# The last maps in eight groups on one engine, new places for scratch and activations, and later additions

## The chip, the cores and the metric

One of the cores of a Trainium2 chip runs the whole program. The metric is the device time of one execution in microseconds (us). Before the change the median of three runs is 831.09 us (830.81 to 831.51).

## What is computed

Thirty-two images of 64 channels and 16 by 16 pixels go through two gated convolution layers, and then, as 256 tokens of 64 channels per image, through four layers with a residual sum each:

```python
x = x + L0_conv(_gn(x))            # one gate from channel maxima and means
x = x + L1_conv(_gn(x))            # three gates (cw, hc, hw), mixed by a softmax per image and channel
t = _to_tokens(x)
t = t + L2_attn(_ln_t(t), ...)     # gated mean over a window of 16 tokens
t = t + L2_ffn(_ln_t(t), ...)      # 8 experts, the best 2 of each token, exact gelu, hidden width 256
t = t + L3_attn(_ln_t(t), ...)     # causal softmax mean over the first axis (the images), per token place
t = t + L3_ffn(_ln_t(t), ...)      # 8 experts again
x = _from_tokens(t, x)
```

The running attention of the fourth line carries a maximum, a sum and a numerator from image to image, so the images have to come in order.

## The kernel before

All tiles lie in the on-chip memory. X, xn and gxn are [128, 16, 256]: two images with their channels fill the 128 partitions, so there are 16 **pairs** of images with 256 pixels each. The program is written by hand for each engine, with semaphores between them; each engine works through its own list in order.

**Prelude (lines 1002 to 1155).** VectorE takes statistics, TensorE runs the small convolutions as band matrices, ScalarE makes the gates. The expert weights come from DMA into wsf; ScalarE rounds them to wsh, and GpSimd forms the rest wsl = wsf - wsh in two pieces, `first` (2048 columns, L439) and `rest` (2320 columns, L451). L439 stands between GpSimd's share of the first layer (L432, L434) and the power for the second norm (L441); L451 stands behind four steps of column sums (L447). On VectorE, L1052 and L1054 apply the first gate, L1071 takes maxima, and L1076 scales the first eight pairs to xn. TensorE transposes four pairs of xn at a time from there (L772). The prelude ends with the gates gcw and ghc, weighted (L1153, L1154; its count is "ahc").

**Last maps (`last_maps`).** The output of the second layer is X plus xn times (gcw over rows + ghc over columns) plus the third branch gxn times its weight. It is formed in four groups of four pairs: an addition (L1161), a product (L1163), a sum into X (L1167), each of 1024 columns, and one final step per pair (L1170). GpSimd does addition and product for groups 2 and 3 (L455, L457) while VectorE does them for 0 and 1. TensorE then transposes two pairs at a time into the memory bank that later holds the experts' hidden sums (L818), and ScalarE copies them to the token tile T (L586). T is a block of 256 columns for each pair.

**Slots.** The rest is a pipeline over the 16 pairs, in alternating slots A k and B k, k from -2 up; `pipeline` writes the first and last slots out and loops over k = 4 to 13. Each slot has up to five tasks, handled by all engines in the same order: `main`, the eight experts of one pair (first matmuls L829/L830, gelu L600, second matmuls L871, a scaling by the router's weight L1210, GpSimd's additions of the four parts L469); `att`, an attention (l2 in B, l3 in A); `prep`, norm and router choice for the next experts; `fin`, the end of an expert sum; and `tail`, the end of an attention. A slot A k with k from 0 to 15 has a main; B k has one from k = 2. So main 0 runs in A0, main 1 in A1, main 2 in A2, main 3 in B2, and B0 and B1 have none.

What the slots do around the change, on VectorE in order: `norm_apply` (L1259), in A `window_mean` and `window_add` (L1399 to L1407), in B `sums` (L1449 to L1453: running sums of the causal attention), `multiply(0)` (L1210), in B `numerators` (L1460) and `causal_out` (L1467, and L1469, which adds the result to the tokens), `low_half` for the attention and for the router (L1270), `project_sum` (L1344, L1346), `multiply(1)`, the router's choice (L1313 to L1332), `score` (L1356), `multiply(2)`, the statistics of the next norms (L1229 to L1250), in B the gate product (L1390) that TensorE's window sums (L936 to L938) read, and `multiply(3)`. TensorE runs main's first matmuls `mm1(0)` and `mm1(1)` at a slot's start, then in A the window sums.

GpSimd forms the power for the next norm (L477), the norm's bias (L482) and three additions of L469 for each main. The third, `add(main, 2)`, waits only until the next slot's `norm_apply` is over. The addition for `fin` comes first in each slot; its sum is transposed by TensorE in `end_sum` (L890).

The last maps are placed by hand: LAST_MAPS names the slot before which TensorE and ScalarE take a group; VectorE takes group 0 before A-2, group 1 in B-2, group 2 before A-1 and group 3 in B-1. All of T is filled before main 0, whose first matmuls wait for the last copy (L846). Slot scratch (wx, wtmp, rt, cph, ctmp, wb, prod) lies in X, other scratch in gxn, and the gelu results hid in xn; these tiles are free by then.

## Time and profile before

| | before |
|---|---|
| median of three runs | 831.09 us |
| the profiled execution | 832.64 us |
| its span on the core | 830.8 us |
| TensorE matmuls busy | 716.4 us (86%) |
| VectorE busy | 626.4 us (75%) |
| ScalarE busy | 529.6 us (64%) |
| GpSimd busy | 289.9 us (35%) |
| chain that ended last: TensorE, VectorE, issue, ScalarE | 50%, 29%, 11%, 8% |
| mean granted clock of TensorE | 0.921 |

The profile shows one execution. PE is TensorE's matmuls, PEld its weight loads, DVE VectorE, ACT ScalarE, POOL GpSimd. Times are microseconds from the start of the span unless they are marked ns. L1052 is line 1052 of the kernel before. A row of the timeline has start, length, engine, line, operation, output and inputs, their shapes and how many instructions are merged; in brackets stands how long the engine was idle before and what ended that. A busy share is an average over stages, so the stages are read one by one.

### The profile page before, as it was taken

The numbers are of one execution on the slowest core, as the hardware profiler recorded it, in microseconds if no ns is written. First come the engines' busy times: TensorE is split into PE (matmuls) and PEld (weight loads), VectorE is DVE, ScalarE is ACT, GpSimd is POOL, SyncE is SP. The second block draws the span as 40 slices with busy tenths as digits, with TensorE's granted clock in tenths as the row PEclk, the third lists the DMA queues.
The fourth block names the chain that finished last, engine by engine and source line by source line (L and its number), as shares of the span: only waits on it lengthen the run. The fifth ranks groups of instructions, "written<-read, shape, count | busy, mean of one in ns | idle before, by whom it ended". The sixth has DMA issues, their size and how long they took to land.

```text
span 830.8 us, 14104 instructions
## 1 busy us (share of the span) xinstructions
PE 716.4 (86%) x3266; PEld 431.5 (52%) x3266; DVE 626.4 (75%) x2196; ACT 529.6 (64%) x1107; POOL 289.9 (35%) x424
## 2 busy tenths in 40 slices
PE   3568813688599999999999999999999999999676
PEld 3468612444455555555555555555555555554443
DVE  6489578556878888787878888888888788866541
ACT  0022101556387878887788788888888887786554
POOL 4444050232233333333434343434333333333131
PEclk8768955599799999999999999999999999999889
DMA  8900000000000000000000000000000000000000
GB/s 193 217 0 1 1 0 0 0 1 0 1 0 1 7 1 8 1 6 0 6 0 6 0 6 6 0 6 0 6 0 6 0 6 1 6 1 7 7 7 7
DMA packets 10240, 10.97 MB, mean 13 GB/s; under 512 B 6304, under 2 KB 8992, under 8 KB 10016
## 3 DMA queue, kind: packets, MB, share of 16 engines
q1 hardware_dynamic: 9840, 9.63, 4.9%
q10 hardware_dynamic: 368, 0.97, 0.5%
q8 instruction: 13, 0.21, 0.1%
q14 instruction: 19, 0.16, 0.1%
HBM read 8.50 MB, written 2.10 MB: 13 GB/s over the span
## 4 chain that ended last, share of the span: by engine, by line
PE 50%; DVE 29%; issue 11%; ACT 8%; POOL 1%; DVEq 1%; DMA 1%; ACTq 0%; POOLq 0%
PE ps L871 18%; PE ps L829 10%; PE ps L830 8%; ACT gxn L638 3%; DVE ts_l L1270 2%; PE ps L925 2%; PE ps L736 2%; PE ps L862 2%; ACT xn L600 2%; PE ps L948 2%; DVE nst_B L1229 2%; ACT ts_l L631 1%; PE ps L772 1%; DVE gxn L1259 1%; DVE X L1210 1%
## 5 line engine op out<-in xcount | busy, mean ns | idle before, releaser
L600 ACT ACTIVATE xn<-ps,b1s 128x512 f32<-128x512 f32 x512 | 330.4, 689 | 100.0 <-PE ps L830 98.0
L871 PE MATMUL ps<-xn,w 128*64 128x512 f32 x1024 | 248.0, 605 | 2.6 <-DVE X L1210 2.6
L829 PE MATMUL ps<-ts_f,wsx 128*128 128x512 f32 x512 | 220.4, 430 | 3.6 <-ACT T L586 3.0
L830 PE MATMUL ps<-ts_f,wsx 128*128 128x512 f32 x512 | 206.8, 404 | 0.0
L829 PEld LDWEIGHTS ps<-ts_f,wsx 128*128 128x128 f32 x512 | 99.7, 195 | 105.4 <-ACT xn L600 49.4
L1210 DVE SCALAR_TENSOR_TENSOR X<-ps,b2s,X 128x512 f32<-128x512 f32 x128 | 96.0, 750 | 62.6 <-PE ps L871 59.5
L871 PEld LDWEIGHTS ps<-xn,w 128*64 128x64 f32 x1024 | 62.6, 136 | 102.5 <-issue 85.8
L830 PEld LDWEIGHTS ps<-ts_f,wsx 128*128 128x128 f32 x512 | 99.8, 195 | 18.0
L469 POOL TENSOR_TENSOR gxn<-gxn,X 128x512 f32<-128x512 f32 x64 | 82.7, 1293 | 62.7 <-DVE X L1210 50.2
L492 POOL TENSOR_TENSOR X<-X 128x32 f32<-128x32 f32 x32 | 8.2, 255 | 265.9 <-DVE rs L1332 265.9
L608 ACT ACTIVATE X<-ps 128x512 f32<-128x512 f32 x128 | 76.4, 597 | 5.6 <-PE ps L862 5.0
L469 POOL TENSOR_TENSOR gxn<-X 128x512 f32<-128x512 f32 x32 | 41.2, 1289 | 70.7 <-DVE X L1210 70.7
L862 PE MATMUL ps<-rT,selpr 128*128 128x512 f32 x128 | 56.0, 438 | 0.0
L1270 DVE TENSOR_TENSOR ts_l<-ps,ts_l 64x256 fp32r<-64x256 f32 x64 | 27.0, 422 | 24.7 <-ACT ts_l L631 23.4
L477 POOL TENSOR_TENSOR nrs_B<-nsm_B,mhalf 128x4 f32<-128x4 f32 x32 | 32.0, 1011 | 29.7 <-DVE nsm_B L1250 29.6
L711 PE MATMUL ps<-X,cst 128*128 128x128 f32 x128 | 24.4, 378 | 19.0 <-DVE X L1054 10.8
L477 POOL TENSOR_TENSOR nrs_A<-nsm_A,mhalf 128x4 f32<-128x4 f32 x32 | 32.7, 1036 | 21.5 <-DVE nsm_A L1250 21.5
L915 PE MATMUL ps<-cst,gxn 128*128 128x128 f32 x128 | 24.1, 289 | 14.2 <-DVE gxn L1259 8.4
L711 PEld LDWEIGHTS ps<-X,cst 128*128 128x128 f32 x128 | 23.8, 291 | 19.4 <-DVE X L1054 11.2
L1270 DVE TENSOR_TENSOR ts_f<-ps,ts_f 64x256 fp32r<-64x256 f32 x64 | 27.0, 423 | 8.6 <-ACT ts_f L631 7.0
L671 ACT ACTIVATE rT<-ps 64x256 fp32r<-64x256 f32 x64 | 24.2, 377 | 13.1 <-PE ps L965 11.4
L925 PE MATMUL ps<-wsx,ts_l 128*128 128x128 f32 (+1 forms) x128 | 21.6, 293 | 10.0 <-DVE ts_l L1270 8.6
(225 smaller groups left out, 1063.4 us busy)
## 6 DMA issues: line engine op xcount, KB each, us to landing
wsf<-ws SPq DMA_DIRECT2D x2, 1092.0 KB, 13.3
X<-x SPq DMA_DIRECT2D x4, 512.0 KB, 7.6
out<-gxn SPq DMA_DIRECT2D x16, 128.0 KB, 1.7
bands<-taps SPq DMA_DIRECT2D x2, 496.0 KB, 9.3
mix<-sel_img ACTq DMA_DIRECT2D x1, 512.0 KB, 4.8
w<-w2a SPq DMA_DIRECT2D x1, 512.0 KB, 15.9
w<-w2b SPq DMA_DIRECT2D x1, 512.0 KB, 15.7
mhw<-hw_rows SPq DMA_DIRECT2D x16, 32.0 KB, 13.6
```

What stands on the lines that cost most here:

```text
L469: pool.tensor_tensor(yT[:], prod[:, 0, :] if p == 1 else yT[:], prod[:, p % 2, :], ALU.add).then_inc(added, 1)
L477: pool.tensor_tensor(nrs[s][:, q], nsm[s][:, q, 5], mhalf[:, q], ALU.pow).then_inc(rstd_done[c], 1)
L600: act.activation(hid[:, e // 2 % 2, e % 2, c, :], hps[e % 2][:, c, :], ACT.Gelu, bias=b1s[:, f, 2 * e + c:2 * e + c + 1]).then_inc(gelu_do ...
L608: act.activation(wb[:, p % 2, :], wps, ACT.Copy).then_inc(wb_ready, 1)
L711: m = pe.matmul(ps[:, bank, half * HB * W:(half + 1) * HB * W], avg, X[:, b, h * W:(h + 1) * W], start=(h == 0), stop=(h == H - 1))
L829: pe.matmul(dst, weights[0], tokens[0], start=True, stop=False)
L830: return pe.matmul(dst, weights[1], tokens[1], start=False, stop=True)
L862: pe.matmul(wps, selpr[:, p * P:(p + 1) * P], rT[ff][:], start=True, stop=True).then_inc(spread_done, 1)
L871: m = pe.matmul(yps[h * D:(h + 1) * D, :], w2[ff][:, 2 * p + h, c, :], hid[:, p % 2, h, c, :], start=(c == 0), stop=(c == NC2 - 1))
L925: m = pe.matmul(mps["l"][:, q * 2 * n:(q + 1) * 2 * n].rearrange("p (r a) -> p r a", r=2), ts[layer][:, q * P:(q + 1) * P], wsx[:, :, at:a ...
L1210: dve.scalar_tensor_tensor(prod[:, q % 2, :], yps, b2s[:, ff, q:q + 1], wb[:, q % 2, :], ALU.add, ALU.mult).then_inc(scaled, 1)
L1270: s.did(dve.tensor_tensor(pair_of(ts[c][others, :], i), pair_of(mps[bank][rows, 0:BT // 2]), pair_of(ts[c][rows, :], i), ALU.subtract))
```

## The change

Five things change.

1. VectorE forms all the last maps, in eight groups of two pairs (512 columns). Group 0 stands before A-2, the others inside the slots B-2, B-1, A0, B0, A1, B1 and A2 (MAPS_AT), behind the low halves. TensorE and ScalarE take the groups before A-2, A-1, A0, B0, A1, B1, A2 and B2 (TURN_AT). From group 3 on, TensorE waits until the gelus of the mains so far are done, since the transposes go to a bank of theirs; the mains 0 to 3 wait for the copies of groups 2, 4, 6 and 7.
2. GpSimd's maps are gone, and its first subtraction of the weights' low part stands behind the column sums, directly ahead of the second.
3. hid lies in wsf, and slot scratch in bands, which the convolutions have done with; xn, X and gxn are still read by the maps.
4. GpSimd's third addition for a main is held further: in A until `sums` of the next B, in B until `window_add` of the next A. The fin addition in B is held until `causal_out` has stored the tokens. Slots without these tasks keep the old wait.
5. In B, `low_half` of the attention comes before both `numerators`; before, it stood between them.

Its core:

```diff
+L3_SUMS = L3_ARG + 5 + 5
...
-        wx = in_x(NT, D + 1)
-        wtmp = in_x(NT, D)
-        tn, pj = {"l2": in_gxn(NT, D)}, {"l2": in_gxn(NT, A_DIM)}
-        tn.update({c: in_gxn(NT, D) for c in ("f0", "l3", "f1")})
-        pj["l3"] = in_gxn(NT, D)
+        wx = in_bands(NT, D + 1)
+        wtmp = in_bands(NT, D)
+        tn, pj = {"l2": in_bands(NT, D)}, {"l2": in_bands(NT, A_DIM)}
+        tn.update({c: in_bands(NT, D) for c in ("f0", "l3", "f1")})
+        pj["l3"] = in_bands(NT, D)
-        rt = [in_x(9, NT, NE) for f in range(2)]
+        rt = [in_bands(9, NT, NE) for f in range(2)]
...
-        cph = in_x(NJ, 2, D)
+        cph = in_bands(NJ, 2, D)
-        ctmp = in_x(NJ, 2, D)
-        hid = xn[:].rearrange("p b t -> p (b t)").rearrange("p (w e c t) -> p w e c t", w=2, e=2, c=NC2)
-        wb = in_x(2, BT)
-        prod = in_x(2, BT)
+        ctmp = in_bands(NJ, 2, D)
+        hid = wsf[:, 0:2 * 2 * NC2 * BT].rearrange("p (w e c t) -> p w e c t", w=2, e=2, c=NC2)
+        wb = in_bands(2, BT)
+        prod = in_bands(2, BT)
...
-        late = T[:, 2 * XG * HW:].rearrange("p (g b t) -> p g b t", g=2, t=HW)
-        branches = [late[:, 0], late[:, 1], mix[:, 0:XG], mix[:, XG:2 * XG]]
+        NLM = BP // 2
+        branches = [mix[:, g % 4 * 2:g % 4 * 2 + 2] for g in range(NLM)]
+        def rows_of(ap, lo, hi):
+            return bc(ap[:, lo:hi, :].unsqueeze(2), [P, hi - lo, H, W])
+        def cols_of(ap, lo, hi):
+            return bc(ap[:, lo:hi, :].unsqueeze(3), [P, hi - lo, H, W])
+        def maps_of(ap, lo=None, hi=None):
+            return (ap if lo is None else ap[:, lo:hi, :]).rearrange("p b (h w) -> p b h w", w=W)
...
-                for group, at in before:
+                for group, at in enumerate(before):
-                slot_of("A", k)
-                slot_of("B", k)
+                for slot in "AB":
+                    for group, at in enumerate(before):
+                        if at == (slot, k) and at != ("A", 0):
+                            last_maps(group)
+                    slot_of(slot, k)
...
-        LAST_MAPS = ((0, ("A", -2)), (1, ("A", -1)), (2, ("B", -1)), (3, ("A", 0)))
+        MAPS_AT = (("A", -2), ("B", -2), ("B", -1), ("A", 0), ("B", 0), ("A", 1), ("B", 1), ("A", 2))
+        TURN_AT = (("A", -2), ("A", -1), ("A", 0), ("B", 0), ("A", 1), ("B", 1), ("A", 2), ("B", 2))
...
-            pool.wait_ge(weights_in, 16 * 7)
-            pool.wait_ge(high_done, 1)
-            pool.tensor_tensor(wsl[:, first], wsf[:, first], wsh[:, first], ALU.subtract).then_inc(low_done, 1)
...
-            pool.tensor_tensor(wsl[:, rest], wsf[:, rest], wsh[:, rest], ALU.subtract).then_inc(low_done, 1)
-            pool.wait_ge(conv_v, CONV_V["ahc"])
-            for g in range(NG // 2, NG):
-                own.did(pool.tensor_tensor(part(branches[g], 0), over_rows(gcw, g), over_cols(ghc, g), ALU.add))
-                pool.wait_ge(conv_p, CONV_P[f"v_{g}"])
-                own.did(pool.tensor_tensor(part(branches[g], 0), part(branches[g], 0), part(xn, g), ALU.mult))
+            pool.wait_ge(weights_in, 16 * 7)
+            for cols in (first, rest):
+                pool.tensor_tensor(wsl[:, cols], wsf[:, cols], wsh[:, cols], ALU.subtract).then_inc(low_done, 1)
...
+                    if slot == "B" and tail is not None:
+                        pool.wait_ge(cv["l3"], (tail + 1) * L3_V)
...
-                    if next_att is not None:
+                    if att is not None and slot == "A":
+                        pool.wait_ge(cv["l3"], att * L3_V + L3_SUMS)
+                    elif att is not None:
+                        pool.wait_ge(cv["l2"], (att + 1) * L2_V)
+                    elif next_att is not None:
...
-            def last_maps(group):
-                for g in (2 * group, 2 * group + 1):
-                    pe.wait_ge(conv_v, CONV_V[f"x2_{2 * g + 1}"])
-                    if g >= 2:
-                        pe.wait_ge(conv_s, CONV_S[f"T_{g - 2}"])
-                    for i in range(2):
-                        for j in range(NJ):
-                            m = pe.transpose(ps[:, g % 2, (i * NJ + j) * P:(i * NJ + j + 1) * P],
-                                             X[:, 2 * g + i, j * P:(j + 1) * P], ident)
-                    own.did(m)
+            def last_maps(g):
+                if g >= 3:
+                    pe.wait_ge(gelu_done, (g - 1) // 2 * 16)
+                pe.wait_ge(conv_v, CONV_V[f"x2_{2 * g + 1}"])
+                if g >= 2:
+                    pe.wait_ge(conv_s, CONV_S[f"T_{g - 2}"])
+                for i in range(2):
+                    for j in range(NJ):
+                        m = pe.transpose(ps[:, g % 2, (i * NJ + j) * P:(i * NJ + j + 1) * P],
+                                         X[:, 2 * g + i, j * P:(j + 1) * P], ident)
+                own.did(m)
...
-                        if first_main:
-                            pe.wait_ge(conv_s, CONV_S[f"T_{2 * NG - 1}"])
+                        if isinstance(main, int) and main < 4:
+                            pe.wait_ge(conv_s, CONV_S[f"T_{(2, 4, 6, 7)[main]}"])
...
-                both = part(branches[g], 0)
-                if g < NG // 2:
-                    own.did(dve.tensor_tensor(both, over_rows(gcw, g), over_cols(ghc, g), ALU.add))
-                    v(f"v_{g}")
-                    own.did(dve.tensor_tensor(both, both, part(xn, g), ALU.mult))
-                    v(f"vx_{g}")
-                else:
-                    dve.wait_ge(conv_p, CONV_P[f"vx_{g}"])
-                own.did(dve.tensor_tensor(part(X, g), part(X, g), both, ALU.add))
+                lo, hi = 2 * g, 2 * g + 2
+                both = maps_of(branches[g])
+                own.did(dve.tensor_tensor(both, rows_of(gcw, lo, hi), cols_of(ghc, lo, hi), ALU.add))
+                v(f"v_{g}")
+                own.did(dve.tensor_tensor(both, both, maps_of(xn, lo, hi), ALU.mult))
+                v(f"vx_{g}")
+                own.did(dve.tensor_tensor(maps_of(X, lo, hi), maps_of(X, lo, hi), both, ALU.add))
-                for bp in range(g * XG, (g + 1) * XG):
+                for bp in range(lo, hi):
...
-                if isinstance(k, int) and slot == "A" and k <= 0:
-                    dve.wait_ge(conv_s, CONV_S[f"T_{1 if k < 0 else 2 * NG - 1}"])
-                    if k == -1:
-                        v(f"x2_{2 * XG - 1}")
+                if isinstance(k, int) and slot == "A" and k in (-2, 0, 2, 3):
+                    dve.wait_ge(conv_s, CONV_S[f"T_{ {-2: 0, 0: 1, 2: 6, 3: 7}[k]}"])
...
-                if isinstance(k, int) and slot == "B" and k == -1:
-                    last_maps(3)
+                low_half(la, layer, att, "l")
-                low_half(la, layer, att, "l")
-                if slot == "B":
-                if isinstance(k, int) and slot == "B" and k == -2:
-                    last_maps(1)
+                if isinstance(k, int) and (slot, k) in MAPS_AT[1:]:
+                    last_maps(MAPS_AT.index((slot, k)))
...
-            pipeline(dve, slots, last_maps, ((0, ("A", -2)), (2, ("A", -1))))
+            pipeline(dve, slots, last_maps, MAPS_AT[:1])
```

## Rows read from the trace of the kernel before

**Rows 1.** Windows view, all engines; columns: stretch, length, then busy us (count) per engine, clock.

```profile
400.00:700.00 300.00, 297.17 (x1387) 168.76 (x1387) 251.55 (x963) 243.93 (x520) 117.92 (x185) 1.00 0.01 3
```

**Rows 2.** Timeline of VectorE, 109 to 125 us.

```profile
109.86 1.22 DVE L1161 TENSOR_TENSOR T<-gcw,ghc 128x1024 f32<-128x1024 f32 x1
111.12 2.83 DVE L1163 TENSOR_TENSOR T<-T,xn 128x1024 f32<-128x1024 f32 x1
113.99 3.24 DVE L1167 TENSOR_TENSOR X<-X,T 128x1024 f32<-128x1024 f32 x1
117.27 5.30 DVE L1170 SCALAR_TENSOR_TENSOR X<-gxn,logit,X 128x256 f32<-128x256 f32 x4
124.52 0.60 DVE L1229 BATCH_NORM_STATS2 nst_B<-T 128x6 f32<-128x64 f32 x4 [1.96 <-ACT T L586]
```

**Rows 3.** Timeline of GpSimd, the same stretch.

```profile
109.91 2.96 POOL L455 TENSOR_TENSOR mix<-gcw,ghc 128x1024 f32<-128x1024 f32 x1 [38.66 <-DVE ghc L1154]
112.95 3.20 POOL L457 TENSOR_TENSOR mix<-mix,xn 128x1024 f32<-128x1024 f32 x1
```

**Rows 4.** Timeline of VectorE, 130 to 143 us.

```profile
130.30 1.23 DVE L1161 TENSOR_TENSOR T<-gcw,ghc 128x1024 f32<-128x1024 f32 x1
...
135.78 0.29 DVE L1344 TENSOR_TENSOR gxn<-ps,sc 128x128 f32<-128x128 f32 x1
...
142.34 0.18 DVE L1399 RECIPROCAL wg<-ps 128x4 f32<-128x4 f32 x1
```

**Rows 5.** Timeline of VectorE, two steps of the prelude.

```profile
45.60 5.10 DVE L1052 TENSOR_TENSOR X<-X,g 128x1024 f32<-128x1024 f32 x1
...
66.18 5.23 DVE L1076 TENSOR_SCALAR xn<-X,mean,rstd 128x256 f32<-128x256 f32 x1
```

**Rows 6.** Timeline of GpSimd, the two subtractions of the prelude.

```profile
45.08 4.53 POOL L439 TENSOR_TENSOR wsx<-wsf,wsx 128x2048 fp32r<-128x2048 f32 x1 [3.18 <-ACT wsx L544]
...
65.98 5.27 POOL L451 TENSOR_TENSOR wsx<-wsf,wsx 128x2320 fp32r<-128x2320 f32 x1
```

**Rows 7.** Timeline of TensorE, three places between 140 and 191 us.

```profile
140.66 0.64 PE L938 MATMUL ps<-X,cst 128*128 128x130 f32 x2
...
158.21 0.79 PE L829 MATMUL ps<-ts_f,wsx 128*128 128x512 f32 x1 [2.97 <-ACT T L586]
...
190.13 0.69 PE L936 MATMUL ps<-X,cst 128*128 128x130 f32 x2 [2.96 <-DVE X L1390]
```

**Rows 8.** View of one line: count, ns min/median/max, first and last start.

```profile
L1451 DVE TENSOR_TENSOR run_sum<-ssum,sx x32: 160/161/1291, 208.0 to 779.4; 128x2 f32<-128x2 f32 x32
...
L1460 DVE SCALAR_TENSOR_TENSOR run_num<-run_num,sx,X x64: 275/280/1344, 210.5 to 780.5; 128x64 f32<-128x64 f32 x64
```

**Rows 9.** Timeline of VectorE, steady stretch.

```profile
446.53 0.42 DVE L1469 TENSOR_TENSOR T<-T,X 128x256 f32 x1
```

**Rows 10.** View of one line, GpSimd's bias product.

```profile
L482 POOL TENSOR_TENSOR nmb_B<-nsm_B,nrs_B x16: 197/216/1090, 147.7 to 712.0; 128x4 f32<-128x4 f32 x16
```

**Rows 11.** Timeline of VectorE, slots B-1, A0 and B0.

```profile
152.59 0.29 DVE L1344 TENSOR_TENSOR gxn<-ps,sc 128x128 f32<-128x128 f32 x1 [0.25 <-PE ps L925]
...
168.12 0.75 DVE L1210 SCALAR_TENSOR_TENSOR X<-ps,b2s,X 128x512 f32<-128x512 f32 x1 [3.71 <-PE ps L871]
...
181.88 0.29 DVE L1344 TENSOR_TENSOR gxn<-ps,sc 128x128 f32<-128x128 f32 x1
```

**Rows 12.** Timeline of ScalarE, ahead of main 0.

```profile
157.07 1.09 ACT L586 ACTIVATE T<-ps 128x512 f32<-128x512 f32 x2
```

**Rows 13.** Timeline of VectorE, slots A1 and A2.

```profile
200.26 0.43 DVE L1356 TENSOR_TENSOR gxn<-gxn,sc 128x256 f32<-128x256 f32 x1 [1.50 <-ACT gxn L646]
...
233.75 0.75 DVE L1210 SCALAR_TENSOR_TENSOR X<-ps,b2s,X 128x512 f32<-128x512 f32 x1 [0.34 <-PE ps L871]
...
235.20 0.19 DVE L1313 TENSOR_TENSOR X<-ps,sc 128x32 f32<-128x32 f32 x1 [0.70 <-PE ps L948]
```

**Rows 14.** Timeline of TensorE, steady stretch.

```profile
450.64 0.60 PE L890 MATMUL ps<-cst,gxn 128*128 128x128 f32 x4
```

More of the change, by code:

```diff
@@ L153, in build, with carve @@
         warm = sb("warm", [P, 1])
-        def carve(tile):
+        def carve(tile, room):
             flat, at = tile[:].rearrange("p b t -> p (b t)"), [0]
@@ L163, in piece @@
                 at[0] += n
-                assert at[0] <= BP * HW
+                assert at[0] <= room
                 names = " ".join("abcd"[:len(shape)])
@@ L167, in carve @@
             return piece
-        in_gxn, in_x = carve(gxn), carve(X)
+        in_gxn, in_bands = carve(gxn, BP * HW), carve(bands, NVEC * P)
         T = sb("T", [P, BP * BLK])
@@ L290, in build @@
                "pa", "pb", "pc", "lmax", "ldiff", "lsum", "lrec", "wts", "acw", "ahc")
-        for g in range(NG):
-            if g < NG // 2:
-                number(CONV_V, f"v_{g}", f"vx_{g}")
-            number(CONV_V, f"vs_{g}", *[f"x2_{b}" for b in range(g * XG, g * XG + XG)])
+        for g in range(NLM):
+            number(CONV_V, f"v_{g}", f"vx_{g}", f"vs_{g}", f"x2_{2 * g}", f"x2_{2 * g + 1}")
         number(CONV_T, "gm0", "gv0", "hsum0", "y0", "gm1", "gv1", "hsum1", "wsum1", *[f"tr_{g}" for g in range(NG)], "ycw",
@@ L300, in build @@
         number(CONV_P, "rstd0", "bnr", f"xa_{NG - 1}", f"x1_{NG - 1}", "rstd1",
-               *[f"cols_{n}" for n in (8, 4, 2, 1)], *[f"{n}_{g}" for g in range(NG // 2, NG) for n in ("v", "vx")])
+               *[f"cols_{n}" for n in (8, 4, 2, 1)])
         def slot_a(k):
@@ L580, in _ @@
             act.wait_ge(high_done, 3)
-            def last_maps(group):
-                for g in (2 * group, 2 * group + 1):
-                    act.wait_ge(conv_t, CONV_T[f"tt_{g}"])
-                    own.did(act.activation(T[:, g * 512:(g + 1) * 512], ps[:, g % 2, :], ACT.Copy))
+            def last_maps(g):
+                act.wait_ge(conv_t, CONV_T[f"tt_{g}"])
+                own.did(act.activation(T[:, g * 512:(g + 1) * 512], ps[:, g % 2, :], ACT.Copy))
             def slots(slot, k, main, fin, att, prep, blk, tail, next_att, next_prep):
@@ L697, in slots @@
                         end_out()
-            pipeline(act, slots, last_maps, LAST_MAPS)
+            pipeline(act, slots, last_maps, TURN_AT)
         @block.tensor
@@ L808, in _, with last_maps @@
             own.did(m)
-            def last_maps(group):
-                for g in (2 * group, 2 * group + 1):
-                    pe.wait_ge(conv_v, CONV_V[f"x2_{2 * g + 1}"])
-                    if g >= 2:
-                        pe.wait_ge(conv_s, CONV_S[f"T_{g - 2}"])
-                    for i in range(2):
-                        for j in range(NJ):
-                            m = pe.transpose(ps[:, g % 2, (i * NJ + j) * P:(i * NJ + j + 1) * P],
-                                             X[:, 2 * g + i, j * P:(j + 1) * P], ident)
-                    own.did(m)
+            def last_maps(g):
+                if g >= 3:
[8 more added lines that the diff above has]
+                own.did(m)
             pe.wait_ge(weights_in, 16 * 7)
@@ L988, in slots @@
                 end_turn()
-            pipeline(pe, slots, last_maps, LAST_MAPS)
+            pipeline(pe, slots, last_maps, TURN_AT)
         @block.vector
@@ L1157, in last_maps @@
             def last_maps(g):
-                both = part(branches[g], 0)
-                if g < NG // 2:
-                    own.did(dve.tensor_tensor(both, over_rows(gcw, g), over_cols(ghc, g), ALU.add))
-                    v(f"v_{g}")
-                    own.did(dve.tensor_tensor(both, both, part(xn, g), ALU.mult))
-                    v(f"vx_{g}")
-                else:
-                    dve.wait_ge(conv_p, CONV_P[f"vx_{g}"])
-                own.did(dve.tensor_tensor(part(X, g), part(X, g), both, ALU.add))
+                lo, hi = 2 * g, 2 * g + 2
[5 more added lines that the diff above has]
+                own.did(dve.tensor_tensor(maps_of(X, lo, hi), maps_of(X, lo, hi), both, ALU.add))
                 v(f"vs_{g}")
-                for bp in range(g * XG, (g + 1) * XG):
+                for bp in range(lo, hi):
                     own.did(dve.scalar_tensor_tensor(X[:, bp, :], gxn[:, bp, :], logit[:, 2, bp:bp + 1], X[:, bp, :],
```

## The prediction

> **What bounds the kernel now.** I read the windows view first, then the order of instructions on each engine around the seam between the convolutions and the token pipeline. Through the middle of the run TensorE sets the time: in the 300 us from 400 on it is busy for 297, at the full granted clock [rows 1]. Nothing that only relieves VectorE or GpSimd there can move the end, so I look for what comes before it, where a wait or a VectorE step ends last.
>
> Three places matter. (a) The last maps: VectorE's first group of four pairs starts at 109.86; its first addition takes 1.22, but the product takes 2.83, the sum 3.24 and the four final steps 5.30 [rows 2]. GpSimd is forming the other maps at that moment [rows 3]. The same group alone, at 130.30, takes 5.48 to the next instruction, with 1.23 for a 1024-column step [rows 4]. So the overlap costs 12.7 - 5.5 = 7.2 us, and nothing hides it: VectorE's first norm waits until 124.52 [rows 2]. (b) The prelude: one multiplication of X (L1052) takes 5.10 us and one scaling to xn (L1076) 5.23 [rows 5], each for as long as a subtraction of GpSimd (L439, L451) runs [rows 6]. (c) The first slots: main 0 starts on TensorE at 158.21, the window sums of the next main slot wait 2.96 for VectorE [rows 7], and in B1 the running sum and the numerators lose time to GpSimd's additions [rows 8].
>
> **How the two engines share.** In (a) each VectorE step ends about a microsecond after a GpSimd instruction ends, and GpSimd's next instruction then ends about 2.2 us after VectorE's: 112.87, 113.95, 116.15, 117.23 [rows 2, 3]. They take turns, one whole instruction each.
>
> **The change, part by part.** Durations are of the profiled execution: span 830.8, 832.64 with what lies around it, 1.55 above the median of 831.09. I add differences to the median.
>
> Size of half a group. A 1024-column step takes 1.23 [rows 4], a 256-column one 0.42 [rows 9]; in between, 512 columns take 0.69. Three of them with 0.03 between, and two final steps of 0.42 each (5.48 less three times 1.26, over four), make 3.0 us.
>
> Prelude. The first subtraction (4.53) leaves 45.08 and goes behind the column sums, directly ahead of the second (5.27) [rows 6]. The multiplication then takes 1.23 instead of 5.10: -3.87, and all up to the scaling of xn starts that much earlier, GpSimd's column sums too, which hang on the same VectorE step. Now two subtractions stand where one stood. The second scaling waits for the first subtraction, some 4.7 with its start, in place of 5.23: -0.5. Then the next subtraction is waiting, and by these turns it gets in before the third scaling [rows 2, 3]: 5.27 less what it overlaps with the scaling ahead of it, +4.9. Net +0.5. Bounds: -4.4 if the second subtraction doesn't get in, +0.7 if both cost their full length. I take the turns, since the rows show two of them in a row [rows 2, 3].
>
> The Trainium skill ("SBUF — State Buffer", section "Who interferes with whom") says that the order of issue decides who blocks, for the whole instruction. Read strictly, scalings issued back to back would keep the port and the second subtraction would come after them; by that the prelude would gain 4.4 in place of losing 0.5. It is the first rival.
>
> First norm. The half group ends 3.0 after 109.86; the chain through transposes and the copy to T took 1.95 from the last map to the norm [rows 2], and is kept as it is. 114.8 in place of 124.52: -9.7.
>
> B-2. Its group falls from 5.48 to 3.0 [rows 4]: -2.45. A-1 had the third group's additions between the window sums and the window mean at 142.34 [rows 4]; without them the mean follows TensorE's last window matmul, which ends at 141.30 [rows 7]: -1.0. B-1: the small product for the norm's bias (L482) takes 1.09 there and 0.22 as a rule [rows 10]; what stalls it is the fourth group's addition, which now comes later: -0.85. So far -14.0. B-1 then pays its half group between the low halves and the projection's sum at 152.59, where 0.25 was idle [rows 11]: +2.8. One copy to T instead of two (1.09 for both) [rows 12] stands ahead of main 0: -0.5. Main 0 starts 11.7 earlier than 158.21 [rows 7], prelude aside.
>
> A0. Its half group has 3.71 idle in front of the first product of main 0 at 168.12 [rows 11]: nothing; without that cover +3.0. B0. VectorE runs through without a gap from 181.88 to the gate product that the window sums wait for, 2.96 long [rows 7, 11], so the half group counts in full; behind it ScalarE's step and copy to T release main 1's matmuls, which then end with the gate product: +3.1. A1. The half group stands ahead of the projection's sum; the score at 200.26 waits 1.50 for ScalarE's tanh [rows 13], and the product in between moves by a microsecond, which its reader on TensorE has in hand: +0.1; +3.0 without that cover. B1. +3.0, minus what the held additions give back: up to 1.29 - 0.16 for the running sum and 1.34 - 0.28 for the first numerators [rows 8], about 2.1. The fin addition, held until the token sum is stored, starts just ahead of the half group and delays its first step by some 0.6, at most 1.3: +1.5, from 0.9 to 2.2. A2. +3.0 less the waits of 0.34 and 0.70 that it fills [rows 13]: +2.0, on TensorE too, since each set of second matmuls waits for the product before. At B2's start TensorE transposes the last group and waits for its copy ahead of main 3: 0.5 of transposes, 0.55 of copy [rows 12] and the hand-over, 1.3 that nothing covers. The stall that held up the low half in B2 goes, -0.4. Together +2.9, from 2.0 to 3.5. B3 gains 0.3 in the same way.
>
> The held additions from then on. VectorE gets up to 2.2 us per pair of slots [rows 8], and TensorE was the bound [rows 1]: 0. Behind a held addition stand, in GpSimd's order, the fin addition, the router's sums and the first addition of the next main. The one that TensorE reads soonest is the fin addition in B: the token sum ends at 446.95 [rows 9], an addition lasts about as long as the 1.29 of the running sum that it stalls [rows 8], and TensorE transposes its result at 450.64 [rows 14]: 2.4 us in hand, 1.9 after the numerators' new place behind the low half. That scratch lies in bands and activations in wsf costs nothing that a row shows. In the last slots the held additions have the same room.
>
> Sum: 0.5 - 11.7 + 3.1 + 0.1 + 1.5 + 2.9 - 0.3 = -3.9. **Forecast 827.2 us**, the span 826.9.
>
> **Rivals.** First, the second subtraction waits behind the scalings. Then the prelude brings -4.4 in place of +0.5: 822.3. For it: a queue of VectorE steps that are ready; against it: the turns [rows 2, 3]. Second, a half group in A0 or A1 is not covered, because the copies to T move ScalarE's tanh or the window mean: one of them in full is +3.0, 830.2, no change that can be told. For it: A1's room is 1.50 against 3.0 [rows 13], with the rest behind a product; against it: both slots then wait for TensorE anyway. Third, slower: the held fin addition reaches TensorE late. The point is 1.9 us later than I place it; beyond that every one of 13 B slots in the TensorE-bound stretch pays, and at 0.5 each that is 6.5: 833.7. Against it: the wait is for a step that ends well ahead; for it: what GpSimd needs to pass a wait that is met late is shown by no row.
>
> **How the numbers follow.** The forecast's own case has 0.56 (825 to 829.4), the first rival 0.18, the second with its like 0.16 (829.4 to 832.8), the third 0.10. 831.09 less 0.2% is 829.4; 0.2% is about what a measurement of this kernel can tell from no change. Faster 0.74, same 0.16, slower 0.10. The range must leave out no more than 0.2: it takes in the first rival and ends at 831.0, which leaves out the third, a part of the second and a little below 821.8.
>
> **What would show it.** Right: a multiplication of 1.2 where 5.10 stood; two long scalings of xn, 4.7 and 5 us; no long step in the map groups but one in B1; main 0 at about 147; a pause of TensorE near 1.3 ahead of main 3; running sums of 0.16 throughout, and the period of a pair of slots unchanged. Wrong: only one long scaling (first rival); the score in A1 or main 0's first product later than TensorE's matmuls (second); the transposes of the fin sum waiting for GpSimd in every B slot (third).

## The result, and the profile after

The changed kernel takes **825.85 us** (median of six, 824.23 to 826.72), the kernel before in the same session 831.38 (830.81 to 832.72): ratio **0.9929, 95% interval 0.9918 to 0.9939**, 5.5 us less. The forecast was 827.2 in a range of 821.8 to 831.0. The profiled executions take 832.64 and 826.31, with spans of 830.8 and 824.5: 6.3 us less. The profiled execution before lies 1.3 us above its median, the one after 0.5, so the spans differ by more than the medians.

| | before | after |
|---|---|---|
| TensorE matmuls busy | 716.4 us | 715.6 us |
| VectorE busy | 626.4 us | 595.2 us |
| GpSimd busy | 289.9 us | 276.7 us |
| chain that ended last: TensorE, VectorE, issue, ScalarE | 50%, 29%, 11%, 8% | 50%, 25%, 10%, 9% |

In the changed kernel L439 and L451 are L462, L1052 is L1063, L1076 is L1087, the map's four steps are L1172 to L1179, L586 is L596, L829 is L840, L871 is L882, L936 is L947 and L1344 is L1353. The experiments' lines lie a few further.

**Prelude.** VectorE's timeline after, the steps that answer to [rows 5], and the second and third scaling by themselves:

```profile
44.39 1.21 DVE L1063 TENSOR_TENSOR X<-X,g 128x1024 f32<-128x1024 f32 x1
...
60.29 11.69 DVE L1087 TENSOR_SCALAR xn<-X,mean,rstd 128x256 f32<-128x256 f32 x8
...
60.61 4.67 DVE L1087 TENSOR_SCALAR xn<-X,mean,rstd 128x256 f32<-128x256 f32 x1
...
65.20 5.16 DVE L1087 TENSOR_SCALAR xn<-X,mean,rstd 128x256 f32<-128x256 f32 x1
```

GpSimd's timeline after, its two subtractions, as in [rows 6]:

```profile
60.41 4.72 POOL L462 TENSOR_TENSOR wsx<-wsf,wsx 128x2048 fp32r<-128x2048 f32 x1
65.10 5.12 POOL L462 TENSOR_TENSOR wsx<-wsf,wsx 128x2320 fp32r<-128x2320 f32 x1
```

The multiplication takes 1.21 us. The second scaling lasts until the first subtraction ends, 4.67 us; then the second subtraction gets in at 65.10, ahead of the third scaling, which lasts until that one ends. The engines take turns, as the forecast had it.

**The first map group and the first norm**, VectorE's timeline after, as in [rows 2]:

```profile
108.00 0.69 DVE L1172 TENSOR_TENSOR mix<-gcw,ghc 128x512 f32<-128x512 f32 x1
108.73 0.69 DVE L1174 TENSOR_TENSOR mix<-mix,xn 128x512 f32<-128x512 f32 x1
109.46 0.69 DVE L1176 TENSOR_TENSOR X<-X,mix 128x512 f32<-128x512 f32 x1
110.19 0.88 DVE L1179 SCALAR_TENSOR_TENSOR X<-gxn,logit,X 128x256 f32<-128x256 f32 x2
113.03 0.60 DVE L1238 BATCH_NORM_STATS2 nst_B<-T 128x6 f32<-128x64 f32 x4 [1.96 <-ACT T L596]
```

No step is stalled; half a group takes 3.09 us. From the first map to the norm 5.03 us pass, where 14.66 did.

**The first mains.** TensorE's timeline after, first matmuls of mains 0 to 3 (main 0 and the window sums answer to [rows 7]):

```profile
144.46 0.79 PE L840 MATMUL ps<-ts_f,wsx 128*128 128x512 f32 x1 [3.64 <-ACT T L596]
...
176.30 0.79 PE L840 MATMUL ps<-ts_f,wsx 128*128 128x512 f32 x1 [1.76 <-ACT T L596]
...
179.88 0.64 PE L947 MATMUL ps<-bands,cst 128*128 128x130 f32 x2
...
211.27 0.79 PE L840 MATMUL ps<-ts_f,wsx 128*128 128x512 f32 x1 [1.75 <-ACT T L596]
...
235.39 0.50 PE L840 MATMUL ps<-ts_f,wsx 128*128 128x512 f32 x1 [0.69 <-ACT T L596]
```

VectorE's timeline after, as in [rows 11, 13]: A0's first product, the half group of B0 and the step behind it, A1's score:

```profile
154.66 0.75 DVE L1219 SCALAR_TENSOR_TENSOR bands<-ps,b2s,bands 128x512 f32<-128x512 f32 x1 [0.95 <-PE ps L882]
...
168.43 0.69 DVE L1172 TENSOR_TENSOR mix<-gcw,ghc 128x512 f32<-128x512 f32 x1
...
171.52 0.29 DVE L1353 TENSOR_TENSOR bands<-ps,sc 128x128 f32<-128x128 f32 x1
...
189.68 0.42 DVE L1365 TENSOR_TENSOR bands<-bands,sc 128x256 f32<-128x256 f32 x1 [0.23 <-ACT bands L656]
```

In A0 0.95 us of idle time is left, in A1 0.23: both half groups are covered. In B0 the next step starts as the group ends.

**Running sums and numerators**, view of one line each, as in [rows 8]: no long one is left.

```profile
L1460 DVE TENSOR_TENSOR run_sum<-ssum,sx x32: 160/161/163, 197.5 to 771.8; 128x2 f32<-128x2 f32 x32
```
The numerators, in the same view:

```profile
L1469 DVE SCALAR_TENSOR_TENSOR run_num<-run_num,sx,bands x64: 273/280/285, 200.3 to 773.0; 128x64 f32<-128x64 f32 x64
```

**Where the 6.3 us came from.** Each stretch ends at a step that both timelines show; its length after less its length before stands beside the forecast's terms.

| stretch | before | after | difference | forecast |
|---|---|---|---|---|
| start to the third multiplication of X (L1052) | 45.60 | 44.39 | -1.21 | 0 |
| to the first map | 64.26 | 63.61 | -0.65 | +0.5 |
| to main 0 | 48.35 | 36.46 | -11.89 | -11.7 |
| to the window sums in A1 (A0, B0) | 31.92 | 35.42 | +3.50 | +3.1 |
| to those in A2 (A1, B1) | 34.29 | 35.17 | +0.88 | +1.6 |
| to those in A3 (A2, B2) | 39.71 | 41.72 | +2.01 | +2.9 |
| to those in A4 (A3, B3) | 39.31 | 38.91 | -0.40 | -0.3 |
| to the last ones, ten pairs of slots on | 389.87 | 390.11 | +0.24 | 0 |
| to the end of the span | 137.49 | 138.71 | +1.22 | 0 |
| sum | 830.8 | 824.5 | -6.3 | -3.9 |

The last stretch has the same work in both. What differs is the clock; windows view after (2 us into the last main but one, and at the end):

```profile
772.50:779.50 7.00, 6.80 (x25) 3.84 (x24) 1.72 (x7) 5.62 (x10) 0.00 (x0) 0.82 0.01 2
818.00:824.00 6.00, 1.70 (x6) 0.90 (x6) 0.84 (x2) 0.39 (x1) 1.16 (x1) 0.61 0.06 22
```

The same two places of the kernel before (the main at the same distance from the last window sums):

```profile
780.00:787.00 7.00, 6.78 (x28) 3.71 (x27) 2.32 (x7) 5.66 (x11) 0.00 (x0) 0.94 0.01 5
825.00:830.00 5.00, 1.09 (x6) 0.62 (x6) 0.84 (x2) 0.38 (x1) 1.10 (x1) 0.86 0.07 26
```

The granted clock is 0.82 where it was 0.94, and 0.61 where it was 0.86; the six last matmuls take 1.70 us, not 1.09.

The first stretch has the same work in both, too. TensorE's timeline, after and then before, the 32 matmuls of row means that VectorE waits for there:

```profile
20.68 5.42 PE L721 MATMUL ps<-X,cst 128*128 128x128 f32 x32
...
20.81 6.50 PE L711 MATMUL ps<-X,cst 128*128 128x128 f32 x32
```

They take 1.08 us less, and their granted clock is 0.66 over the first 5 us where it was 0.50 (windows view from their start). The other 0.13 of the -1.21 is there when VectorE starts on the first input, at 6.37 in place of 6.49.

### The profile page after: what moved, and what is told of

The parts are those of the page before. It is cut to its first block, busy times and chain, and to the rows that moved or that the text cites. A ratio compares the mean times of both kernels' runs of the same rounds, so it can differ in the third digit from the quotient of the medians.

```text
span 824.5 us, 14128 instructions
## 1 busy us (share of the span) xinstructions
PE 715.6 (87%) x3266; PEld 430.6 (52%) x3266; DVE 595.2 (72%) x2212; ACT 530.6 (64%) x1107; POOL 276.7 (34%) x420
## 4 chain that ended last, share of the span: by engine, by line
PE 50%; DVE 25%; issue 10%; ACT 9%; POOL 3%; DMA 1%; DVEq 1%; ACTq 0%; POOLq 0%
PE ps L882 17%; PE ps L840 10%; PE ps L841 8%; ACT bands L648 4%; POOL nrs_B L482 3%; DVE ts_l L1279 2%; PE ps L746 2%; PE ps L936 2%; PE ps L873 2%; ACT wsf L610 2%; DVE nst_B L1238 1%; ACT ts_l L641 1%; DVE xn L1087 1%; PE ps L959 1%; PE ps L782 1%
## 5 line engine op out<-in xcount | busy, mean ns | idle before, releaser
L610 ACT ACTIVATE wsf<-ps,b1s 128x512 f32<-128x512 f32 x512 | 331.1, 690 | 102.0 <-PE ps L841 100.1
L882 PE MATMUL ps<-wsf,w 128*64 128x512 f32 x1024 | 248.0, 605 | 3.6 <-DVE bands L1219 3.3
L840 PE MATMUL ps<-ts_f,wsx 128*128 128x512 f32 x512 | 220.7, 431 | 8.4 <-ACT T L596 7.8
L840 PEld LDWEIGHTS ps<-ts_f,wsx 128*128 128x128 f32 x512 | 99.6, 195 | 110.9 <-ACT wsf L610 49.7
L1219 DVE SCALAR_TENSOR_TENSOR bands<-ps,b2s,bands 128x512 f32<-128x512 f32 x128 | 95.9, 749 | 79.1 <-PE ps L882 77.0
L474 POOL TENSOR_TENSOR gxn<-gxn,bands 128x512 f32<-128x512 f32 x64 | 81.8, 1279 | 115.5 <-DVE T L1478 62.9
L882 PEld LDWEIGHTS ps<-wsf,w 128*64 128x64 f32 x1024 | 62.8, 136 | 103.3 <-issue 86.9
L497 POOL TENSOR_TENSOR bands<-bands 128x32 f32<-128x32 f32 x32 | 8.2, 255 | 224.4 <-DVE rs L1341 224.4
L618 ACT ACTIVATE bands<-ps 128x512 f32<-128x512 f32 x128 | 76.4, 597 | 3.7 <-PE ps L873 3.0
L474 POOL TENSOR_TENSOR gxn<-bands 128x512 f32<-128x512 f32 x32 | 41.2, 1288 | 69.3 <-DVE bands L1219 69.3
L926 PE MATMUL ps<-cst,bands 128*128 128x128 f32 x128 | 24.2, 290 | 15.4 <-DVE bands L1268 9.8
L926 PEld LDWEIGHTS ps<-cst,bands 128*128 128x128 f32 x128 | 15.4, 144 | 27.5 <-DVE bands L1268 10.5
```

What stands on the lines that cost most here:

```text
L474: pool.tensor_tensor(yT[:], prod[:, 0, :] if p == 1 else yT[:], prod[:, p % 2, :], ALU.add).then_inc(added, 1)
L610: act.activation(hid[:, e // 2 % 2, e % 2, c, :], hps[e % 2][:, c, :], ACT.Gelu, bias=b1s[:, f, 2 * e + c:2 * e + c + 1]).then_inc(gelu_do ...
L618: act.activation(wb[:, p % 2, :], wps, ACT.Copy).then_inc(wb_ready, 1)
L840: pe.matmul(dst, weights[0], tokens[0], start=True, stop=False)
L882: m = pe.matmul(yps[h * D:(h + 1) * D, :], w2[ff][:, 2 * p + h, c, :], hid[:, p % 2, h, c, :], start=(c == 0), stop=(c == NC2 - 1))
L926: m = pe.transpose(mps[bank][:, i * P:(i + 1) * P], two, ident)
```

## Experiments

All times are medians beside runs of the kernel before on the same chip, whose medians were 831.41 to 831.81.

**1. Hold both subtractions until the column products are done.**

```diff
             pool.wait_ge(weights_in, 16 * 7)
+            pool.wait_ge(conv_v, CONV_V["zcw"])
             for cols in (first, rest):
```

> The changed kernel with one more wait: GpSimd starts its two subtractions of the weights only when VectorE has the column products (zcw) behind it, so both run beside the maxima that VectorE takes of TensorE's transposes and beside the gap of 6 us ahead of the gates, and no scaling of xn has one beside it. Theory (the eight scalings take 11.69 us because VectorE and GpSimd take turns, one whole instruction each): they fall to about 8 x 0.33 = 2.7 us, the first map starts 8 to 9 us earlier, the time is about 817.5 us. Rival 1 (the scalings are long for another reason, ScalarE's scaling of the other half beside them): 11.7 us again, 825.9 us. Rival 2 (the turns only move to the maximum of 4.41 us and the small products behind it): half of it is given back, about 821.5 us.

Measured 818.24 us, ratio 0.9825 (0.9810 to 0.9840). VectorE's timeline of this run: the eight scalings, the first maximum of TensorE's transposes, the maximum of xn.

```profile
60.28 2.66 DVE L1088 TENSOR_SCALAR xn<-X,mean,rstd 128x256 f32<-128x256 f32 x8
...
66.67 0.69 DVE L1103 TENSOR_REDUCE zhw<-ps 128x8 f32<-128x512 f32 x1 [2.26 <-PE ps L783]
...
70.39 4.41 DVE L1110 TENSOR_REDUCE zhc<-xn 128x256 f32<-128x4096 f32 x1
```

GpSimd's timeline of this run:

```profile
64.58 9.62 POOL L463 TENSOR_TENSOR wsx<-wsf,wsx 128x2048 fp32r<-128x2048 f32 x2 [4.25 <-DVE zcw L1097]
```

The scalings fall by 9.03 us, and the first map stands 56.57 us behind the third multiplication, not 63.61; some 2 us go into the wait for TensorE's transposes. Both rivals fall: the subtractions run from 64.58 to 74.20 beside the maxima, and these take 0.69 and 4.41 as they do alone in the changed kernel. The stall was never GpSimd's work as such, but which of VectorE's steps it stands beside. That the maxima are free agrees with the Trainium skill ("SBUF — State Buffer", section "Who interferes with whom"): on trn2 a reduction never contends with GpSimd.

**2. Put the first subtraction back.**

```diff
+            pool.wait_ge(weights_in, 16 * 7)
+            pool.wait_ge(high_done, 1)
+            pool.tensor_tensor(wsl[:, first], wsf[:, first], wsh[:, first], ALU.subtract).then_inc(low_done, 1)
             pool.wait_ge(conv_v, CONV_V["var1"])
...
-            for cols in (first, rest):
+            for cols in (rest,):
```

> Undoes the move of the first subtraction alone: it stands again ahead of the power for the second norm, the second one behind the column sums. Theory: the third multiplication of X takes 5.1 us again (+3.9), and only one scaling of xn is long, the eight take 7.5 us instead of 11.69 (-4.2); with the column sums later again the first map moves by what the two traces show, +0.65 us: 826.5 us. My forecast's own sum (the move costs 0.5) would give 825.4 us. Rival (the second subtraction is nearly free in the changed kernel, the gain of the multiplication is real): 829 to 830 us.

Measured 825.22 us, ratio 0.9921 (0.9908 to 0.9935): no different from the changed kernel. In its trace the multiplication takes 5.38 us (+4.17), the eight scalings 7.52 (-4.17), and the first map stands 63.67 us behind the multiplication, against 63.61. The move is worth nothing: a subtraction stalls VectorE by 4.17 us, about its own length, in the one place as in the other. The rival of a nearly free second subtraction falls.

**3. Take the holds away.**

```diff
-                    if slot == "B" and tail is not None:
-                        pool.wait_ge(cv["l3"], (tail + 1) * L3_V)
...
-                    if att is not None and slot == "A":
-                        pool.wait_ge(cv["l3"], att * L3_V + L3_SUMS)
-                    elif att is not None:
-                        pool.wait_ge(cv["l2"], (att + 1) * L2_V)
-                    elif next_att is not None:
+                    if next_att is not None:
```

> Undoes the held additions alone: the third addition waits for the next slot's norm as in the kernel before, and the end addition in B isn't held. Theory (the holds pay only where VectorE sets the time, in B1 and a little in B2): running sum and numerators each lose about 1 us in B1 again, the low half in B2 0.4; 827.5 to 828 us, and the period of a pair of slots stays 38.98 us. Rival 1: every B slot of the middle stretch pays 0.3 to 0.5, 830 to 834 us. Rival 2: the holds are worth nothing even in B1 (their additions only move to the map steps), 825.9 us.

Measured 826.07 us, ratio 0.9928 (0.9914 to 0.9942): the time doesn't show the holds. VectorE's timeline of this run in B1:

```profile
196.35 1.26 DVE L1454 TENSOR_TENSOR run_sum<-ssum,sx 128x2 f32<-128x2 f32 x1
...
202.89 0.69 DVE L1166 TENSOR_TENSOR mix<-gcw,ghc 128x512 f32<-128x512 f32 x1
```

The same places of the changed kernel:

```profile
197.47 0.16 DVE L1460 TENSOR_TENSOR run_sum<-ssum,sx 128x2 f32<-128x2 f32 x1
...
203.14 0.95 DVE L1172 TENSOR_TENSOR mix<-gcw,ghc 128x512 f32<-128x512 f32 x1
```

The sum loses 1.10, the map step gets 0.26 back. The second run is the one to compare with, as its mains begin at the same clock: there a wait of 0.36 for TensorE stood behind the sums, and the numerators (with their gap) are 0.20 shorter, so B1 pays about 1.10 - 0.36 + 0.20 - 0.26 = 0.68 without the holds; the projection's sum behind the half group starts 60.76 us behind main 0 where it started 60.16, and the window sums in A2 are 0.60 later too. By main 3 the two differ by 1.5. The other 0.9 arises at those window sums, where the granted clock is 0.50 instead of 0.72 from 65 to 70 us behind main 0's start. From 400 to 690 us VectorE is busy for 243 us without the holds and 229 with them, and the period of a pair of slots is 39.00 and 39.01: what the holds spare there is idle time.

**4. B0's half group into A0.** Group 3 goes between A0's norm and its window mean, group 4 takes its old place.

```diff
                 norm_apply()
+                if isinstance(k, int) and (slot, k) in {('A', 0): 3}:
+                    last_maps({('A', 0): 3}[slot, k])
                 if slot == "A":
...
-                if isinstance(k, int) and (slot, k) in MAPS_AT[1:]:
-                    last_maps(MAPS_AT.index((slot, k)))
+                if isinstance(k, int) and (slot, k) in {('B', -2): 1, ('B', -1): 2, ('A', 0): 4, ('A', 1): 5, ('B', 1): 6, ('A', 2): 7}:
+                    last_maps({('B', -2): 1, ('B', -1): 2, ('A', 0): 4, ('A', 1): 5, ('B', 1): 6, ('A', 2): 7}[slot, k])
```

> VectorE forms group 3 in A0 between the norm and the window mean, where it is idle for 4.27 us, and group 4 behind the low halves of A0, in the place of group 3, where the changed kernel leaves 0.95 us idle; B0 forms none. TensorE and ScalarE take the groups where they did. Theory (a half group of 3.09 us costs nothing in a slot whose wait is longer, and costs its full length in B0, where VectorE runs without a gap): B0 gains 3.1 us, about 822.8 us. Rival (the 4.27 us are not room, as the mean's reader waits for it and the group ends after TensorE's window sums; or TensorE's next bound in B0, the wait for the copy of group 4, stays): 824.5 to 826 us.

Measured 823.18 us, ratio 0.9890 (0.9875 to 0.9906): 2.7 less, as the theory had it. The mean waits 0.41 us where it waited 4.27, the first product still 0.81; the half group moved for nothing. TensorE then runs from main 1's first matmuls into the window sums without waiting for VectorE, but keeps its pause for the copy ahead of main 1 (1.77 us).

**5. Both edits.** The edits of 1 and 4 together.

> Both edits at once: GpSimd's subtractions wait for the column products, and groups 3 and 4 are both formed in A0. Theory (one shortens the chain of the prelude, the other the chain of B0; they share nothing): 825.85 - 7.6 - 2.7 = 815.6 us. Rival (the level at which TensorE's clock stands in the first slots decides more than VectorE's chain there): anywhere from 814 to 818 us, with A0 or A1 at another level than in the runs before.

Measured 813.93 us, ratio 0.9787 (0.9769 to 0.9804): 1.7 below the sum of the two. The first map stands 54.94 us behind the multiplication, another 1.63 less than with the first edit alone, with the same instructions: TensorE's matmuls of row and column means ahead of the transposes take 12.24 us at a granted clock of 0.86, where they took 13.46 at 0.78. So the rival's clock plays in, and what is left shows no effect of the one edit on the other.

**6. All eight groups before main 0.** The groups stand before A-2, in B-2 (two), A-1 (two) and B-1 (three); TensorE and ScalarE take them there and before A0.

```diff
-        TURN_AT = (("A", -2), ("A", -1), ("A", 0), ("B", 0), ("A", 1), ("B", 1), ("A", 2), ("B", 2))
+        TURN_AT = (('A', -2), ('A', -1), ('A', -1), ('B', -1), ('B', -1), ('A', 0), ('A', 0), ('A', 0))
...
-                if isinstance(k, int) and (slot, k) in MAPS_AT[1:]:
-                    last_maps(MAPS_AT.index((slot, k)))
+                for g in ({('B', -2): (1, 2), ('A', -1): (3, 4), ('B', -1): (5, 6, 7)}.get((slot, k), ()) if isinstance(k, int) else ()):
+                    last_maps(g)
```

> The changed kernel with its eight groups on VectorE, but all formed before main 0: 0 before A-2, 1 and 2 in B-2, 3 and 4 in A-1, 5 to 7 in B-1; TensorE and ScalarE take them before main 0 too. It tells what the spreading past main 0 is worth by itself, without GpSimd's part. Theory: five more half groups ahead of main 0 are 15.5 us, less some 2 of idle time in A-1 and B-1, with two more copies 0.5 each: main 0 about 14 us later; B0, B1, A2 and B2 give back 3.1, 1.2 and 2.6: 825.85 + 14.5 - 6.9 = 833 us, slower than the kernel before. Rival (it is GpSimd's absence that brings the gain, and a half group costs the same wherever it stands): 826 to 827 us.

Measured 834.39 us, ratio 1.0035 (1.0021 to 1.0049): slower than the kernel before. From the first map to main 0 pass 53.04 us, 16.6 more; from main 0 to the last window sums 532.75, 8.6 less than in the changed kernel. The rival falls: taking the maps from GpSimd doesn't pay by itself, the spreading behind main 0 does.

**7. The changed kernel once more.** No edit.

> The changed kernel itself once more, for a second profile: whether its start (the gate's second product at 44.39 us in the first profile, 45.60 in the kernel before) and the level of TensorE's clock at main 0 and at the end are its own or vary from execution to execution. Theory (both vary): another start within 44.3 to 45.7 us and slots that differ by up to a microsecond; the median within 1 us of 825.85. Rival (they are the kernel's own): the same start and the same slots to 0.1 us.

Measured 825.90 us, ratio 0.9928 (0.9915 to 0.9941). The profile repeats: the third multiplication at 44.38, main 0 36.46 behind the first map, window sums to 0.03 us until A3. The theory (both vary) falls for these two profiles, but they don't show that start and clock pattern are the kernel's own: its twelve executions spread from a span of 822.4 us at a mean granted clock of 0.928 to 824.9 at 0.921, and both profiles are among those at 0.920 and 0.921. Over the ten kernels run here that multiplication starts between 44.3 and 45.7, with nothing ahead of it edited.

**8. Early groups denser, late ones later.** From the first experiment on: groups 2 to 4 in A0, 5 in A1, 6 in B2, 7 in A3; none in B-1, B0, B1, A2. TensorE and ScalarE take two groups each in B0 and B1, which have no main.

```diff
+        TURN_AT = (('A', -2), ('A', -1), ('B', 0), ('B', 0), ('B', 1), ('B', 1), ('A', 3), ('B', 3))
...
                 norm_apply()
+                if isinstance(k, int) and (slot, k) in {('A', 0): 2}:
+                    last_maps({('A', 0): 2}[slot, k])
...
+                if isinstance(k, int) and (slot, k) in {('B', -2): 1, ('A', 0): 3, ('A', 1): 5, ('B', 2): 6, ('A', 3): 7}:
+                    last_maps({('B', -2): 1, ('A', 0): 3, ('A', 1): 5, ('B', 2): 6, ('A', 3): 7}[slot, k])
...
+                if isinstance(k, int) and (slot, k) in {('A', 0): 4}:
+                    last_maps({('A', 0): 4}[slot, k])
```

> The subtractions wait as in the run before. VectorE forms group 1 in B-2, groups 2, 3 and 4 in A0 (ahead of the window mean, behind the low halves, behind the second product: idle there are 4.27, 3.71 and 3.46 us), 5 in A1, 6 in B2 and 7 in A3, none in B-1, B0, B1 and A2. TensorE and ScalarE take groups 2 and 3 in B0, 4 and 5 in B1 (slots without a main, so that main 1 and main 2 wait for no copy), 6 in A3 and 7 in B3. Theory (a half group costs only where VectorE runs without a gap): B-1 gains 2.8 and 0.5 for a copy, B0 3.1, B1 1.2, A2 2.0; main 1 and 2 gain about 0.7 each of their 1.75 of waiting; one more pause of 1.3 for TensorE: about 818.2 - 9.5 = 808.7 us. Rival (TensorE's own work at the lower clock is next in A1 and B1, and the three groups in A0 delay the gates that B0 needs): half of it, about 814 us.

Measured 813.46 us, ratio 0.9780 (0.9763 to 0.9797), no better than 5. From the first map to main 0 pass 6.95 us less than there, and from main 0 to the last window sums 7.35 more. In A0 the window sums now wait 1.65 us for the gate product, and that slot is 2.2 longer; A2 to B3 together are 6.5 longer. TensorE's timeline of this run in B2 and at the start of A3: the transposes of the expert sums wait for the router's steps, which stand behind the half group, and the main in A3 for the copy of group 6.

```profile
233.01 0.63 PE L902 MATMUL ps<-cst,gxn 128*128 128x128 f32 x4 [2.71 <-DVE bands L1325]
...
240.92 0.50 PE L841 MATMUL ps<-ts_f,wsx 128*128 128x512 f32 x1 [0.69 <-ACT T L597]
```

**9, 10. The late groups back, then one moved within its slot.** As 8, with group 6 in B1 and 7 in A2, behind the low halves; then group 7 ahead of them.

```diff
                 multiply(0)
+                if isinstance(k, int) and (slot, k) in {('A', 2): 7}:
+                    last_maps({('A', 2): 7}[slot, k])
                 low_half(la, layer, att, "l")
```

> As the run with groups 2 to 4 in A0, but groups 6 and 7 stand where the changed kernel has them, behind the low halves of B1 and A2 (taken by TensorE and ScalarE in A2 and B2). Theory (in B2 and A3 a half group is no freer than in A2, since it stands ahead of the router's steps for which TensorE waits; so the two of them, with a pause of TensorE each, gave back what the early slots had gained): the early gain of 6 us against the run with both edits stays but for B1's 1.2: 813.9 - 4.8 = 809 us. Rival (the early gain is lost anyway, as TensorE's own matmuls set the time from main 1 on): 813 to 814 us.

> The same with group 7 moved inside A2, from behind the low halves to ahead of the first of them, where VectorE waits 2.8 us for ScalarE's copy. Theory (the place within the slot decides: there only 3.09 - 2.8 us and the wait for the copy count): 1.5 to 2 us less than with group 7 behind the low halves, 807 to 807.5 us. Rival (what A2 pays is TensorE's pause for the copy ahead of main 3, not VectorE's steps): the same time as the run beside it within 0.5 us.

Measured 810.50 us, ratio 0.9749 (0.9736 to 0.9762), and **809.40 us, ratio 0.9730 (0.9717 to 0.9743)**, the fastest: 22.0 below the kernel before. VectorE's timeline of the ninth run, where it waits for ScalarE's copy:

```profile
204.97 0.87 DVE L1280 TENSOR_TENSOR ts_l<-ps,ts_l 64x256 fp32r<-64x256 f32 x2 [2.80 <-ACT ts_l L642]
```

And of the tenth, where the half group fills that wait:

```profile
205.38 0.88 DVE L1180 SCALAR_TENSOR_TENSOR X<-gxn,logit,X 128x256 f32<-128x256 f32 x2
206.30 0.87 DVE L1280 TENSOR_TENSOR ts_l<-ps,ts_l 64x256 fp32r<-64x256 f32 x2
```

From the router's first step in B1 to that in A2 the tenth takes 18.15 us, the ninth 19.75: 1.6 less by the place within one slot, and 1.1 in the medians, where 1.5 to 2 was expected. Both rivals fall, though of main 0's 6.95 us the ninth run keeps 3.4 in the median, not 4.8.

## Why the forecast was right, and where it missed

The direction, the mechanism and most terms held: half a group 3.09 (3.0), the multiplication 5.10 to 1.21, main 0 -11.89 (-11.7), A0 and A1 covered, B0's group in full, TensorE's transposes and pause ahead of main 3 (1.34, forecast 1.3), the steady stretch unmoved. The total was short by 1.6 us of the medians and 2.4 of the spans; the misses have both signs. That the start (-1.21) and the end (+1.22), both priced at nothing, cancel is luck.

- **"Net +0.5" for the prelude.** The turns were right: scalings of 4.67 and 5.16, +4.20 on the eight against -3.89 on the multiplication. But the path between the multiplication and TensorE's transposes became 0.16 us shorter, not 0.5 longer, as the statistics between them took 0.46 less, and the rest of the -0.65 lies in the transposes. The second run, which has the old order, also reaches its first map in 63.67: the edit itself is worth -0.06. A term of half a microsecond lay below what the clock does there.
- **"+1.5" for B1, "+2.9" for A2 and B2.** Measured +0.88 for A1 and B1 (forecast 1.6) and +2.01 (2.9). The score in A1 waits 0.23 and no reader was delayed. The priced steps of A2 and B2 came as forecast, as TensorE's timeline after shows for the second matmuls of main 2:

```profile
227.06 1.94 PE L882 MATMUL ps<-wsf,w 128*64 128x512 f32 x8 [0.87 <-DVE bands L1219]
...
232.18 1.94 PE L882 MATMUL ps<-wsf,w 128*64 128x512 f32 x8 [0.90 <-DVE bands L1219]
```

  With the 1.34 ahead of main 3, less 0.31 behind it, that is 2.8 of the 2.9. The forecast had no term for the head of A2, from the window sums to main 2's first second matmuls; windows view after, then before:

```profile
215.05:221.52 6.47, 4.56 (x27) 3.46 (x26) 2.93 (x10) 5.09 (x13) 1.01 (x2) 0.99 0.00 0
...
224.42:231.76 7.34, 6.08 (x25) 4.81 (x26) 2.89 (x10) 5.08 (x13) 1.01 (x2) 0.77 0.00 0
```

  It is 0.87 shorter at a granted clock of 0.99 where it was 0.77. The head of A1 is 0.34 shorter in the same way (0.89 for 0.71), and B1, from the end of main 1 on, comes to +1.21. On VectorE's timeline that is 3.35 for the half group with its delayed first step (0.26, forecast 0.6), less 1.10 for the running sum, of which a wait of 0.36 takes a part back, 1.0 for the numerators and 0.47 of a wait for TensorE that the group fills. The holds alone gave back 0.6 (experiment 3) and not 1.5: only 0.20 of the numerators' 1.0 comes back without them. The rest may belong to the low half's new place, which no run undoes.
- **"+3.1" for B0** came out as +3.50 for A0 and B0 together, +0.30 by the end of main 0 and +3.20 behind it. From 4 to 8 us behind main 0's start the granted clock is 0.76, where it was 0.90; the fourth experiment gives back 2.7 for B0's group.
- **"Tail 0"** measured +1.22, by the clock at the end, with the same instructions.
- **The start, -1.21,** was no term at all. All but 0.13 of it is the granted clock over TensorE's matmuls of row means, 0.66 for 0.50. It repeats in the second profile of the same kernel, and other kernels have other starts; what sets the clock there stays open.

Of the rivals, the first (the second subtraction behind the scalings) is refuted by the row at 65.10; the second didn't occur, both half groups were covered; the third (the held end addition late at TensorE) would have lengthened every pair of slots, and ten of them grew by 0.24 us in all.

## What to carry to other kernels

Where GpSimd and VectorE take turns, as here, a long GpSimd instruction is charged to whatever product, sum or scaling of VectorE it meets, and moving it from one such step to another was worth nothing (2); beside VectorE's reductions it was free, 7.6 us for one wait (1). Price a moved step by the idle time of its new place, not by the engine's busy share: the same half group cost nothing in A0 and 1.6 us more or less by its place inside A2 (4, 10), and in slots with idle time of VectorE it still delayed TensorE, since the router's steps stood behind it (8). In these profiles TensorE's clock alone moved stretches with the same instructions by 0.3 to 1.6 us, either way; don't quote terms below that as findings.

## What the runs showed of the hardware that was not expected

- VectorE's maxima of xn (4.41 us) and of TensorE's transposes (0.69) lose nothing beside GpSimd's subtractions, while a scaling of 0.40 us becomes 4.67 or 5.16.
- TensorE's clock comes back at another distance behind the same event in runs whose order of work is the same there. Windows view, from 4 to 8 us behind main 0's start, the changed kernel:

```profile
148.46:152.46 4.00, 3.81 (x16) 2.95 (x15) 2.68 (x6) 2.41 (x5) 0.00 (x0) 0.76 0.00 0
```

The second experiment, same view and place:

```profile
149.15:153.15 4.00, 3.78 (x19) 1.99 (x19) 3.58 (x8) 3.56 (x8) 0.00 (x0) 1.00 0.00 0
```

16 matmuls fit in the one and 19 in the other. Whether that goes with the kernel or with the execution these profiles don't show.
